# Two weight loads in flight, exchanged block places and a new product order in a chip-wide attention and feed-forward kernel

**Profile.** How to read it: one execution, slowest core, us unless ns; L and a number is a source line. 1 busy time by engine, 2 the same in 40 slices (tenths; PEclk the granted TensorE clock), 3 DMA queues, 4 the chain that set the end, 5 groups by cost and what they waited for, 6 DMA issues and landing times.

```text
span 1425.5 us, 23707 instructions; the slowest of 8 cores (1412.5 to 1425.5 us)
## 1 busy us (share of the span) xinstructions
PE 1397.0 (98%) x7918; PEld 769.3 (54%) x7918; DVE 1052.0 (74%) x1578; ACT 572.6 (40%) x1029; POOL 276.5 (19%) x226
## 2 busy tenths in 40 slices
PE   7998999999999999999999999999999999999998
PEld 4443444444444444444444477377485584774863
DVE  5756794286688776876963988778797787887884
ACT  3666400545754355524024046065073280460640
POOL 0534600252345434500110000000000001000000
PEclk9999999999999999999999999999999999999999
DMA  8669854736994356478887762843925818619444
GB/s 257 210 170 244 192 112 89 192 67 175 232 217 108 119 178 176 113 160 166 150 286 235 203 211 70 249 185 119 280 104 171 281 52 257 245 63 280 162 148 177
DMA packets 140293, 253.25 MB, mean 178 GB/s; under 512 B 95376, under 2 KB 95376, under 8 KB 125584
## 3 DMA queue, kind: packets, MB, share of 16 engines
q1 hardware_dynamic: 125952, 184.63, 43.8%
q0 software_dynamic: 12112, 58.73, 17.3%
q10 hardware_dynamic: 2112, 8.39, 1.9%
HBM read 190.91 MB, written 62.91 MB: 178 GB/s over the span
## 4 chain that ended last, share of the span: by engine, by line
PE 89%; DMA 7%; DVE 2%; issue 1%; SPq 1%; ACT 0%; DVEq 0%; POOL 0%; ACTq 0%; POOLq 0%
PE psum L617 23%; PE psum L721 21%; PE psum L397 15%; PE psum L699 7%; PE psum L549 5%; PE psum L485 5%; PE psum L440 5%; PE psum L566 4%; DMA w<-w1t 2%; PE psum L459 2%; DMA w<-w2p_d 1%; DMA w<-w2t 1%; PE psum L526 1%; PE psum L517 1%; DMA ln<-lns 1%
## 5 line engine op out<-in xcount | busy, mean ns | idle before, releaser
L617 PE MATMUL psum<-w,hs 128*128 128x512 bf16 x1120 | 243.8, 379 | 4.6 <-DMA w<-w2p_d 4.4
L1030 ACT ACTIVATE h_sb<-x_sb,cf 128x256 bf16<-128x256 f32 x384 | 174.4, 503 | 59.7 <-DVE x_sb L1489 22.9
L1019 ACT COPY x_sb<-psum 128x512 f32<-128x512 f32 x144 | 78.5, 575 | 290.6 <-PE psum L721 290.6
L617 PEld LDWEIGHTS psum<-w,hs 128*128 128x128 bf16 x1120 | 109.2, 98 | 138.2 <-issue 7.4
L1409 DVE TENSOR_TENSOR hs<-h_sb 128x2048 bf16<-128x2048 bf16 x70 | 84.3, 1221 | 61.6 <-PE psum L617 41.8
L397 PE MATMUL psum<-ln,wu_sb 128*128 128x512 bf16 x512 | 118.7, 379 | 1.0 <-DVE prod L1267 1.0
L699 PE MATMUL psum<-wo_sb,prod 128*128 128x512 bf16 x512 | 114.1, 379 | 0.0
L397 PE MATMUL psum<-ln,wq_sb 128*128 128x512 bf16 x512 | 113.1, 379 | 0.0
L549 PE MATMUL psum<-l3c,w 128*128 128x512 bf16 x512 | 111.2, 379 | 0.8 <-DVE w L1301 0.8
L1423 DVE TENSOR_TENSOR x_sb<-psum,x_sb 128x512 f32<-128x512 f32 x140 | 90.3, 685 | 27.8 <-PE psum L617 25.3
L440 PE MATMUL psum<-wk_sb,ln 128*128 128x512 bf16 x448 | 99.7, 384 | 4.5 <-DMA ln<-lns 4.5
(11 more groups left out here) (149 smaller groups left out, 2192.3 us busy)
## 6 DMA issues: line engine op xcount, KB each, us to landing
w<-w2p_d SPq DMA_DIRECT2D x78, 1024.0 KB, 9.5
x_sb<-x_d POOLq DMA_DIRECT2D x32, 512.0 KB, 8.1
out<-x_sb POOLq DMA_DIRECT2D x31, 512.0 KB, 8.6
ln_d<-lns SPq DMA_DIRECT2D x8, 1024.0 KB, 8.7
xa<-x ACTq DMA_DIRECT2D x4, 2048.0 KB, 9.7
xr<-x SPq DMA_DIRECT2D x4, 2048.0 KB, 10.6
x_sb<-x SPq DMA_DIRECT2D x4, 2048.0 KB, 13.9
w<-w1t POOLq DMA_DIRECT2D x8, 1024.0 KB, 11.4
```

Of the source, the lines that this page charges most:

```text
L617: mm = e.matmul(bank(2 * (i % 2) + 1 - v), a, unit(t, pos)[:, kk * 512:(kk + 1) * 512], start=(kc == 0), stop=(kc == 15), skip_group_check ...
L1019: e.copy(scratch(d, i), src).then_inc(a_c, 1)
L1030: e.activation(h_sb[:, c * T + 256 * th:c * T + 256 * th + 256], scratch(d, i)[:, q * 256:(q + 1) * 256], AF.Gelu, bias=b1s[:, c:c + 1]).t ...
```

**Timings so far.**

| what | value |
| --- | --- |
| time, median of 3 runs | 1430.24 us (1426.58 to 1432.5) |
| profiled execution, its own time | 1427.01 us |
| its span (slowest core, core 7) | 1425.5 us |
| spans of the eight cores | 1412.5 to 1425.5 us |
| TensorE busy | 1397.0 us (98%) |
| VectorE busy | 1052.0 us (74%) |
| ScalarE busy | 572.6 us (40%) |
| GpSimd busy | 276.5 us (19%) |
| moved by DMA | 253.25 MB, 178 GB/s |
| granted TensorE clock | 0.996 to 0.999 of full speed on every core |

**Task.**

```
x = x + attention(layernorm(x))      # linear attention: relu(q), relu(k), kv = k^T v, clamp, q kv, norm, gate u, Wo, bo
x = x + ffn(layernorm(x))
# ffn, per batch element (S = 4096 rows, D = 1024, H = 4096):
h   = gelu(x W1^T + scale * x m1^T + b1)     # m1, m2: products of 16 rows of the normed x
out = h W2^T + scale * h m2^T + b2
```

**Modification.** Four things. (1) GpSimd issues the next weight load when the load before the last has landed, and not the last one; W1 blocks 5 to 7 and W2 units 0, 4 and 5 exchange places in SBUF, and all of W1 is loaded ahead of W2. (2) For tile 0 the loads of x1 come ahead of the last W2 unit, and VectorE adds b2 ahead of that unit's fold. (3) From tile 2 on the product order is 3, 4, 6, 2, 1, 5, 7; product 6 accumulates in PSUM on top of 3, and 7 on top of 1, so VectorE makes 20 additions per tile and not 24, and other positions of the ring are kept, loaded ahead and reused. (4) The scratch quarters of the W1 stage, and what the first copies wait for, follow the new order; the transposing load of the next l3 comes one unit later and no longer waits for the x1 quarter.

```diff
-PRODS = (3, 4, 2, 5, 6, 1, 7)
+PRODS1 = (3, 4, 2, 5, 6, 1, 7)
+PRODS2 = (3, 4, 6, 2, 1, 5, 7)
-INTO = {1: ((C11, 1), (C22, 1)), 2: ((C21, 1), (C22, -1)), 3: ((C12, 1), (C22, 1)),
...
+INTO2 = {3: ((C12, 1),), 4: ((C11, 1), (C21, 1)), 6: ((C22, 1),), 2: ((C21, 1), (C22, -1)),
+         1: ((C22, 1),), 5: ((C12, 1), (C11, -1)), 7: ((C11, 1),)}
+ONTOP = (6, 7)
-KEPT = {3: 3, 5: 5}
+KEPT1 = {3: 3, 5: 5}
+KEPT2 = {3: 3, 7: 5}
...
-    w1_sb = [at("w1_%d" % i, 4096, BF16, W1O + 8 * KB * i) for i in range(8)]
-    w2_sb = [at("w2_%d" % i, 4096, BF16, W2O + 8 * KB * i) for i in range(8)]
+    w1_sb = [at("w1_%d" % i, 4096, BF16, o) for i, o in enumerate(
+        [W1O + 8 * KB * i for i in range(5)] + [W2O, W2O + 32 * KB, W2O + 40 * KB])]
+    w2_sb = [at("w2_%d" % i, 4096, BF16, o) for i, o in enumerate(
+        [W1O + 40 * KB, W2O + 8 * KB, W2O + 16 * KB, W2O + 24 * KB, W1O + 48 * KB, W1O + 56 * KB,
+         W2O + 48 * KB, W2O + 56 * KB])]
...
-    SCR = (((0, 1), (1, 1), (2, 0), (3, 0)), ((2, 1), (3, 1), (0, 0), (1, 0)),
-           ((0, 1), (1, 1), (2, 1), (3, 1)), ((2, 0), (3, 0), (0, 0), (1, 0)))
+    SCR = (((2, 1), (3, 1), (2, 0), (3, 0)), ((0, 1), (1, 1), (0, 0), (1, 0)),
+           ((2, 1), (3, 1), (0, 1), (1, 1)), ((2, 0), (3, 0), (0, 0), (1, 0)))
...
                         mm = e.matmul(bank(2 * (i % 2) + 1 - v), a, unit(t, pos)[:, kk * 512:(kk + 1) * 512],
-                                      start=(kc == 0), stop=(kc == 15), skip_group_check=True)
+                                      start=(kc == 0 and (t == 1 or m not in ONTOP)), stop=(kc == 15),
+                                      skip_group_check=True)
...
             if d == 0 and i == 0:
-                e.wait_ge(d_out[C12], 16 * t)
+                e.wait_ge(d_out[C22], 16 * t)
...
             elif d == 1 and i == 0:
-                e.wait_ge(d_out[C22], 16 * t)
+                e.wait_ge(d_out[C12], 16 * t)
...
         for n, s in enumerate(W2ORDER):
+            if n == 7:
+                e.wait_ge(d_b2, 16)
+                for q in QORDER:
+                    add_b2(0, q)
...
-            for pos in range(8 if t == 1 else 7, 14):
+            for pos in range(8, 14) if t == 1 else STREAMED2[5:]:
                 load_unit(t, pos)
-                if pos == 8 and 1 < t < NT - 1:
-                    e.wait_ge(d_xq[C11], 16 * (t + 1))
+                if pos == 9 and 1 < t < NT - 1:
                     turn_l3(t + 1)
             if t + 1 < NT:
-                for pos in (0, 1, 2, 4, 6):
+                for pos in STREAMED2[:5]:
...
         e.wait_ge(d_w1[3], 16)
-        e.dma_start(out=w1_sb[4][:], in_=w1_d[4]).then_inc(d_w1[4], 16)
+        load_w1(4)
+        e.wait_ge(p_u, 56)
+        load_w1(5)
         e.wait_ge(d_w1[4], 16)
-        e.wait_ge(p_u, 56)
-        load_w2(0)
-        e.wait_ge(d_w2[0], 16)
         e.wait_ge(d_x1s[0], 64)
         e.wait_ge(a_a3, 28)
+        load_w1(6)
+        e.wait_ge(d_w1[5], 16)
+        load_w1(7)
+        e.wait_ge(d_w1[6], 16)
+        e.wait_ge(p_u, 64)
+        load_w2(0)
+        e.wait_ge(d_w1[7], 16)
         load_w2(1)
-        e.wait_ge(d_w2[1], 16)
-        e.wait_ge(p_u, 64)
-        for b in (5, 6, 7):
-            e.dma_start(out=w1_sb[b][:], in_=w1_d[b]).then_inc(d_w1[b], 16)
-            e.wait_ge(d_w1[b], 16)
+        e.wait_ge(d_w2[0], 16)
         load_w2(2)
...
         for n in (4, 5, 6):
+            e.wait_ge(d_w2[n - 2], 16)
             load_w2(n)
-            e.wait_ge(d_w2[n], 16)
+        e.wait_ge(d_x1s[0], 64)
+        e.wait_ge(d_x1s[1], 64)
+        e.wait_ge(a_a3, 32)
+        for q in QORDER:
+            e.dma_start(out=quad(x1_sb, q), in_=quad_d(x1_d[0], q)).then_inc(d_xq[q], 16)
+        e.wait_ge(d_w2[5], 16)
         e.wait_ge(d_l3s, 128)
         load_w2(7)
-        e.wait_ge(d_x1s[0], 64)
-        e.wait_ge(d_x1s[1], 64)
-        for q in QORDER:
-            e.dma_start(out=quad(x1_sb, q), in_=quad_d(x1_d[0], q)).then_inc(d_xq[q], 16)
```

More of the change, by code:

```diff
@@ L21, with prods, into, kept @@
 W2ORDER = (0, 4, 5, 6, 1, 2, 3, 7)
-PRODS = (3, 4, 2, 5, 6, 1, 7)
+PRODS1 = (3, 4, 2, 5, 6, 1, 7)
+PRODS2 = (3, 4, 6, 2, 1, 5, 7)
 C11, C12, C21, C22 = range(4)
-INTO = {1: ((C11, 1), (C22, 1)), 2: ((C21, 1), (C22, -1)), 3: ((C12, 1), (C22, 1)),
-        4: ((C11, 1), (C21, 1)), 5: ((C12, 1), (C11, -1)), 6: ((C22, 1),), 7: ((C11, 1),)}
-HALFSUM = {2: 0, 5: 1, 6: 0, 1: 1, 7: 0}
+INTO1 = {1: ((C11, 1), (C22, 1)), 2: ((C21, 1), (C22, -1)), 3: ((C12, 1), (C22, 1)),
+         4: ((C11, 1), (C21, 1)), 5: ((C12, 1), (C11, -1)), 6: ((C22, 1),), 7: ((C11, 1),)}
+INTO2 = {3: ((C12, 1),), 4: ((C11, 1), (C21, 1)), 6: ((C22, 1),), 2: ((C21, 1), (C22, -1)),
+         1: ((C22, 1),), 5: ((C12, 1), (C11, -1)), 7: ((C11, 1),)}
+ONTOP = (6, 7)
 QORDER = (C21, C12, C22, C11)
-KEPT = {3: 3, 5: 5}
+KEPT1 = {3: 3, 5: 5}
+KEPT2 = {3: 3, 7: 5}
 RING = (4, 1, 0, 2, 7)
[L35 to L38, removed]
+UNITS = tuple((m, hh) for m in PRODS1 for hh in (0, 1) if (m, hh) not in ((4, 1), (2, 1)))
+NS = len(UNITS)
+STREAMED1 = tuple(p for p in range(14) if p not in KEPT1)
+STREAMED2 = tuple(p for p in range(14) if p not in KEPT2)
+RINGED = [(1, p) for p in STREAMED1 if p != 1] + [(t, p) for t in range(2, NT) for p in STREAMED2]
+SUMS = ((6, 0), (1, 0), (7, 0), (6, 1), (1, 1), (7, 1))
+def prods(t):
+    return PRODS1 if t == 1 else PRODS2
+def into(t, m):
+    return INTO1[m] if t == 1 else INTO2[m]
+def kept(t):
+    return KEPT1 if t == 1 else KEPT2
+def content(t, pos):
+    return prods(t)[pos // 2], pos % 2
 PARTS = ("m3", "m1", "m4", "m5", "m2", "m6", "m7")
@@ L223, in unit @@
     def unit(t, pos):
-        if pos in KEPT:
-            return w2_sb[KEPT[pos]]
+        if pos in kept(t):
+            return w2_sb[kept(t)[pos]]
         if (t, pos) == (1, 1):
@@ L229, in unit, with stored @@
         return w2_sb[RING[RINGED.index((t, pos)) % 5]]
-    def stored(pos):
-        if pos in TPOS:
-            n = TPOS.index(pos)
+    def stored(c):
+        if c in SUMS:
+            n = SUMS.index(c)
             return d_us[n % 2], 16 * (n // 2 + 1)
-        return (d_us[2], 48) if pos in (4, 6, 7) else (d_us[3], 48)
+        return (d_us[2], 48) if c[0] in (2, 5) else (d_us[3], 48)
     def chunk1(b, jj, k):
@@ L265, in build_nc @@
     for t in range(1, NT):
-        for i, m in enumerate(PRODS):
+        for i, m in enumerate(prods(t)):
             for v in (0, 1):
-                for q, sign in INTO[m]:
+                for q, sign in into(t, m):
                     count += 1
@@ L576, in ffn2_products @@
                 i, hh = pos // 2, pos % 2
-                m = PRODS[i]
+                m = prods(t)[i]
                 if t == 1 and pos < 4:
                     e.wait_ge(v_t, pos + 1)
-                elif (t > 1 or pos >= 8) and pos not in KEPT:
+                elif (t > 1 or pos >= 8) and pos not in kept(t):
                     n = RINGED.index((t, pos))
@@ L588, in ffn2_products @@
                     e.wait_ge(a_hs, 64 * (t - 1) - 8)
-                if m in HALFSUM:
+                if i >= 2:
                     e.wait_ge(v_hs, 10 * (t - 1) + 2 * (i - 2) + hh + 1)
@@ L615, in ffn2_products @@
                         else:
-                            a = hs[HALFSUM[m]][:, kc * 256 + v * 128:kc * 256 + (v + 1) * 128]
+                            a = hs[i % 2][:, kc * 256 + v * 128:kc * 256 + (v + 1) * 128]
                         mm = e.matmul(bank(2 * (i % 2) + 1 - v), a, unit(t, pos)[:, kk * 512:(kk + 1) * 512],
-                                      start=(kc == 0), stop=(kc == 15), skip_group_check=True)
+                                      start=(kc == 0 and (t == 1 or m not in ONTOP)), stop=(kc == 15),
+                                      skip_group_check=True)
                     if hh:
@@ L1340, in dve, with add_b2 @@
         e.wait_ge(a_e2, 4)
+        def add_b2(t, q):
+            e.wait_ge(d_xq[q], 16 * (t + 1))
+            e.tensor_add(quad(x1_sb, q), quad(x1_sb, q),
+                         b2b[:, 512 * (q % 2):512 * (q % 2) + 512].unsqueeze(1).to_broadcast(
+                             [128, 2, 512])).then_inc(v_yb, 1)
         for n, s in enumerate(W2ORDER):
+            if n == 7:
+                e.wait_ge(d_b2, 16)
+                for q in QORDER:
+                    add_b2(0, q)
             e.wait_ge(d_w2[n], 16)
@@ L1351, in dve @@
                                            ALU.mult, ALU.add).then_inc(v_f2, 1)
[L1352 to L1359, removed]
-        for q in QORDER:
-            add_b2(0, q)
         e.wait_ge(v_yb, 4)
@@ L1375, in dve @@
                 if n >= 2:
-                    e.wait_ge(*stored(TPOS[n - 2]))
+                    e.wait_ge(*stored(SUMS[n - 2]))
                 e.tensor_add(hs[n % 2][:], part(*lhs, hh)[:], part(*rhs, hh)[:]).then_inc(v_tp, 1)
@@ L1386, in half_sum @@
         def half_sum(t, m, hh):
-            i = PRODS.index(m)
+            i = prods(t).index(m)
             n = 10 * (t - 1) + 2 * (i - 2) + hh
```

(70 more changed lines are left out.)

**Estimate beforehand.** TensorE, busy 98% of the span, was taken to bound the kernel, so only its waits could go. Gains of 0.8 and 3.5 us less 1.5 us for the copy made about 3 us less: 1427.0 us, range 1419.5 to 1435.

**After the run.** Change in run time: +0.88%.

| | before | changed |
| --- | --- | --- |
| median of 10 runs each | 1431.01 us | 1444.51 us |
| ratio | | 1.0088, interval 1.0066 to 1.0109 |
| profiled execution, its own time | 1427.01 us | 1436.69 us |
| its span, slowest core | 1425.5 us (core 7) | 1435.1 us (core 4) |
| TensorE busy | 1397.0 us | 1398.7 us |

The change makes the kernel slower by 0.9%, 12.6 us of 1431 by the ratio.

A forecast was written before the change was run, and what follows sets the result against it.

The forecast's parts named there:

- nothing more comes of it: Tile 0's W2 stage: W2 folds and b2 end earlier, but VectorE already waited 1.00 us for TensorE; no gain.
- TensorE bounds the kernel, and the change can only take away waits: Whole kernel: TensorE is busy 98% of the span and no matmul is removed, so only its waits can go.
- 0.8 us for the fold of the last W1 block: W1 loads: two in flight bring blocks 5 to 7 before VectorE is free, removing TensorE's 0.8 us wait.
- 3 to 4 of 4.4 us from the streamed units: Tile 2's product stage: units 11 and 12 get 17 us, not 13.8, to land; 3 to 4 of 4.4 us back.
- 0 to 3 us for tile 2's first copy, which waits for the store of a quarter of tile 1: Tile 2's first copy: new wait for the 8.6 us store of tile 1's C22; 0 to 3 us lost, once.
- The way to a slower time: W1 block 4 delayed, stores and transposes crowded: 5 us, plus 3 in the copy, nothing regained: 1438; slower by over 0.5%: 0.12.

**Why the prediction was wrong.**

I forecast 1427 us, 3 us less than before; measured were 1444.5, and slower by 0.9%.

**The main cause.** The last of the eight W2 units and the transposing load of l3 (the normed x, read back transposed from DRAM) for tile 1 start together and delay each other, and TensorE waits for the unit. Both wait for the last of the eight stores of that normed x to DRAM (ln3). Before the change this store landed in 5.9 us and held back neither: the l3 load waited for TensorE, and the unit, last of a row of loads, was issued 31 us after the l3 load. With two weight loads in flight the store takes 43.7 us on the slowest core, the row is done before it lands, and it then releases both within 0.5 us. They take 35.7 and 38.7 us; with the l3 load held back they took 13.0 and 7.0. The fold of that unit is all that stands between TensorE and the rest of tile 0's W2 stage, so TensorE waits 7.1 us on the slowest core and then runs at the lower clock for some microseconds, 2.3 us more. With the l3 load held back until the unit had landed, and nothing else changed, the kernel took 1429.5 us, 0.28% below the kernel before (interval 0.06 to 0.51%), and no core waited there; a second kernel with the same hold was at 1.0008 of it (0.9982 to 1.0035). That edit alone undoes the loss; that it also makes the kernel faster than before, the two runs together do not show.

Profiled execution against profiled execution the sum is +7.1 + 2.3 for this stall, -0.8 for the W1 fold, -5.6 from tile 1 on, +3.9 after the last matmul and +2.7 ahead of it all, mostly scatter: 9.6 us.

**The step that failed** was that the W2 folds and the addition of b2 end earlier and "nothing more comes of it". It put at nothing what measured 9.4 us. Seven of eight units were indeed folded early, by 699.5 us on the slowest core. The eighth was folded from 728.5 us on, where it had been 712.9. I had followed the average load and not the one that hangs on another queue's store, and had asked what two loads in flight bring, not what they hold up: the ln3 store went from 5.9 to 43.7 us, and was back at 10.1 with one load in flight.

The Trainium skill, in DMA: Bandwidth & Descriptors, section Queues, rings and completion order, says that each DMA engine takes turns between the queue rows that have work, a packet at a time. The trace agrees for the store: from 650 to 660 us the queue of the weight loads and that of the stores moved 173 packets each, with 83.6% and 18.5% of the DMA engines' time. With one load in flight the loads' queue had pauses, and the store moved in them (571 packets against 32 from 645.8 to 651.7 us in the kernel before). That the unit and the l3 load together need nearly twice the sum of their parts is a measurement of these runs, not that rule, and why is open: with one load in flight the l3 load ran beside a weight load too, and took 14.2 us.

**TensorE bounds the kernel, and the change can only take away waits.** The bound was right (97% busy after), the conclusion not: a change that removes no matmul can add waits, and it added more than it removed.

**0.8 us for the fold of the last W1 block.** Right; the 24 folds run in one piece and the wait is gone.

**3 to 4 of 4.4 us from the streamed units.** Right in kind, and somewhat more came back: no core of the changed kernel waits for a unit. With the new product order alone no core does either, the kernel takes 0.9978 of the time before (0.9956 to 1.0000), and in the changed kernel the stretch from tile 1 to the last stage is 5.6 us shorter than before.

**0 to 3 us for tile 2's first copy, which waits for the store of a quarter of tile 1.** It cost nothing on any core of the changed kernel; with the stall gone it was 0.9 to 1.8 us on four cores. The size was right.

**The way to a slower time** named the crowding of stores and transposes beside two loads, which is the right kind, but priced it together with a late W1 block 4 at 5 us; no W1 block made TensorE wait. With 3 us for the copy it gave 1438.

**Not foreseen at all:** 4 us between the last matmul and the end, 5.1 before and 9.0 to 9.3 after, on all cores. They come with the changed loads (two in flight, exchanged places and order, x1 and b2 ahead of the last unit) and stayed through the other edits: with the last tile in the old order 9.1 to 9.3, with one load in flight 9.1 to 9.3, with the l3 load held back 9.1 to 9.2 in two kernels. With the product order alone they are absent (5.0 to 5.3). The last store lands 2.3 us after its issue either way. They are not the number of GpSimd's instructions: two waits more in the kernel before left 5.1, two fewer in the changed one with the l3 load held back left 9.1 to 9.2. Their cause is open, and places, order and x1 loads were not tried one by one.

The profiled execution explains 9.6 us. The median lies some 3 us higher; the slowest cores of the other executions show clocks down to 0.988, which would fit a longer stall, but no trace shows it.

**What to carry to other kernels.**

When a row of transfers is made faster, look for the one that is last and ask which event releases it and what else that event releases; if a transposing load and a weight load start together, order them by who is needed first. A transfer that is early costs bandwidth to one that is needed: list the stores in flight beside it, and what waits for them. Take a transfer's time from its issue to its landing, and not to the next thing issued behind it, which may wait for another engine. And read each stage's own gaps after a change, as a gain of 5 us in one stage and a loss of 12 in two others look like one small number.

**What was not expected of the hardware.**

A 1 MB store on SyncE's queue, behind a 2 MB store, took 5.9 us beside weight loads one at a time and 43.7 us beside two in flight on GpSimd's queue (4.9 to 12.4 and 39.9 to 45.6 us over the cores of these runs).

A transposing load of 1 MB and a casting load of 1 MB (2 MB read) took 7.0 and 13.0 us one after the other, and 38.7 and 35.7 us together, at 44 GB/s with the DMA engines occupied all the time (share 1.19). The first 11 us of the pair ran beside the last x1 loads, but in part so did the load that took 13.0 us. A transposing load beside weight loads was not always so slow: 18.7 us in the kernel before, 14.2 with one load in flight.

In a stall of 7.1 us of TensorE the granted clock fell, to a mean of 0.61 in 727 to 729 us. It was still 0.57 in the five microseconds from 730 us, with TensorE busy again, and 1.00 in the five after.
